# Emitting the ScalarE work of attention, LayerNorm and gate/up as one block per stage

### What does this kernel compute?

```python
x = hidden_states                                   # (2, 4096, 2048)
q, k, v = x @ Wq, x @ Wk, x @ Wv                    # 16 query heads, 4 key/value heads, 128 wide
scores  = q @ k.T / 128                             # each query sees itself and 511 tokens before it
attn    = softmax(scores) @ v
y1      = layernorm(x + attn @ Wo)
h       = silu(y1 @ Wg.T) * (y1 @ Wu.T)             # 8192 wide, W = (int - 128) * scale
out     = layernorm(y1 + h @ Wd.T)
```

### Which lines change?

In attention, in the squares of LayerNorm and in gate/up, the ScalarE instructions were emitted in one block per item, chunk or tile. Now one block per stage (per half of the tokens in LayerNorm) holds the loop. The semaphore counts that other engines wait for are worked out ahead, since their blocks are now written before or after it. The matmuls on the squares are put into one block in the same way. The instructions, their operands, waits and order on each engine are otherwise the same; LayerNorm's single-row operations stay as they were.

```diff
-            c_exp = [None] * NIT
+            c_exp = [ss0_attn + n + 1 for n in range(NIT)]
...
-                @block.scalar
-                def _(s, n=n):
-                    if n < NIT:
-                        if n == 0:
-                            s.wait_ge(sq, p0_sq)
-                        s.wait_ge(vv, c_msk[n])
-                        if n >= 2:
-                            s.wait_ge(tm, c_tD[n - 2])
-                        c_exp[n] = inc(
-                            s.activation(abv(probs_o + 640 * (n % 2), 640), scs[n % 2][:, :], AF.Exp,
-                                         bias=0.0, scale=1.0 / 128.0,
-                                         accum_out=sums_sb[:, 2 * (n % 2):2 * (n % 2) + 1]), "ss")
...
+            @block.scalar
+            def _(s):
+                s.wait_ge(sq, p0_sq)
+                for n in range(NIT):
+                    s.wait_ge(vv, c_msk[n])
+                    if n >= 2:
+                        s.wait_ge(tm, c_tD[n - 2])
+                    got = inc(
+                        s.activation(abv(probs_o + 640 * (n % 2), 640), scs[n % 2][:, :], AF.Exp,
...
-                    for k in range(KC):
-                        @block.scalar
-                        def _(s, k=k, tt=tt):
+                    @block.scalar
+                    def _(s, tt=tt):
+                        for k in range(KC):
                             if k >= 2:
                                 s.wait_ge(tm, c_smm[k - 2])
...
-                        @block.tensor
-                        def _(t, k=k):
+                    @block.tensor
+                    def _(t):
+                        for k in range(KC):
                             t.wait_ge(ss, c_sq[k])
...
-                        @block.scalar
-                        def _(s, i=i, ii=ii, tt=tt):
-                            s.wait_ge(tm, c_g[i][tt])
-                            if i >= 1:
-                                s.wait_ge(vv, c_h[i - 1][tt])
...
+                @block.scalar
+                def _(s, half=half):
+                    for i in range(32):
+                        ii = 32 * half + i
+                        for tt in range(2):
+                            s.wait_ge(tm, c_g[i][tt])
+                            if i >= 1:
+                                s.wait_ge(vv, c_h[i - 1][tt])
```

More of the change, by code:

```diff
@@ L257, in build_nc @@
             NIT = len(items)
+            ss0_attn = cnt["ss"]
             c_mm = [None] * NIT
             c_msk = [None] * NIT
-            c_exp = [None] * NIT
+            c_exp = [ss0_attn + n + 1 for n in range(NIT)]
             c_rec = [None] * NIT
@@ L350, in _ @@
                             ALU.mult, ALU.mult), "vv")
+            @block.scalar
[7 more added lines that the diff above has]
+                        s.activation(abv(probs_o + 640 * (n % 2), 640), scs[n % 2][:, :], AF.Exp,
+                                     bias=0.0, scale=1.0 / 128.0,
+                                     accum_out=sums_sb[:, 2 * (n % 2):2 * (n % 2) + 1]), "ss")
+                    assert got == c_exp[n]
             if debug and "attn" in dumps:
@@ L428, in _ @@
                         inc(last, "tm")
-                    c_sq = [None] * KC
-                    c_smm = [None] * KC
-                    for k in range(KC):
-                        @block.scalar
-                        def _(s, k=k, tt=tt):
+                    tm0_sq = cnt["tm"]
+                    c_smm = [tm0_sq + k + 1 for k in range(KC)]
+                    ss0_sq = cnt["ss"]
+                    c_sq = [ss0_sq + k + 1 for k in range(KC)]
+                    @block.scalar
+                    def _(s, tt=tt):
+                        for k in range(KC):
                             if k >= 2:
                                 s.wait_ge(tm, c_smm[k - 2])
-                            c_sq[k] = inc(
+                            got = inc(
                                 s.activation(sq_sb[:, 512 * (k % 2):512 * (k % 2) + 512],
@@ L439, in _ @@
                                              AF.Square), "ss")
-                        @block.tensor
-                        def _(t, k=k):
+                            assert got == c_sq[k]
+                    @block.tensor
+                    def _(t):
+                        for k in range(KC):
                             t.wait_ge(ss, c_sq[k])
[L444 to L447, removed]
+                            got = t.matmul(psS2[:1, :], onc_sb[:, :1],
+                                           sq_sb[:, 512 * (k % 2):512 * (k % 2) + 512],
+                                           start=(k == 0), stop=(k == KC - 1))
+                            assert inc(got, "tm") == c_smm[k]
                     tm_sums = cnt["tm"]
@@ L548, in build_nc @@
                 c_u = [None] * 32
-                c_sil = [[None, None] for _ in range(32)]
+                ss0_ffn = cnt["ss"]
+                c_sil = [[ss0_ffn + 2 * i + tt + 1 for tt in range(2)] for i in range(32)]
                 c_h = [[None, None] for _ in range(32)]
@@ L604, in _ @@
                             v.wait_ge(ss, c_sil[i][tt])
[L605 to L608, removed]
+                            v.wait_ge(tm, c_u[i])
                             c_h[i][tt] = inc(
@@ L614, in _ @@
                                                        ALU.mult, ALU.mult), "vv")
+                @block.scalar
[6 more added lines that the diff above has]
+                                s.wait_ge(vv, c_h[i - 1][tt])
+                            got = inc(
+                                s.activation(sq_sb[:, 512 * tt:512 * tt + 512],
+                                             psG[i % 2][:, 512 * tt:512 * tt + 512], AF.Silu,
+                                             bias=0.0, scale=scl_sb[:, ii:ii + 1]), "ss")
+                            assert got == c_sil[i][tt]
                 barrier()
```

### Where does the old version spend its time?

The page is one execution under the profiler, slowest core; times in us unless marked ns, Lnnn a source line. Parts: engine busy times, 40 slices in busy tenths (PEclk is TensorE's granted clock), DMA queues, the critical chain, the costliest instruction groups (busy, mean ns, idle before and its releaser), DMA issues.

```text
span 2960.6 us, 23991 instructions; the slowest of 8 cores (2929.8 to 2960.6 us)
## 1 busy us (share of the span) xinstructions
PE 2112.6 (71%) x9360; PEld 935.1 (32%) x9360; DVE 577.2 (19%) x996; ACT 682.7 (23%) x826; POOL 246.3 (8%) x345
## 2 busy tenths in 40 slices
PE   0799444444696448888888688868888886888841
PEld 0344233333341013333333233323333332333200
DVE  0111566666311330000000000000000000000033
ACT  0000455555204522222222000012222221000242
POOL 1000000000000001111111111111111111111000
PEclk9999555555698769899999899989999998999975
DMA  9242000000140037666666666566666665666202
GB/s 216 34 74 47 18 1 1 1 1 1 31 76 7 0 76 128 123 116 119 121 114 114 112 116 128 100 128 116 123 131 115 125 116 106 120 119 124 42 0 113
DMA packets 50208, 248.34 MB, mean 84 GB/s; under 512 B 5809, under 2 KB 7986, under 8 KB 37170
## 3 DMA queue, kind: packets, MB, share of 16 engines
q0 software_dynamic: 49232, 228.61, 42.3%
q1 hardware_dynamic: 866, 18.20, 1.7%
HBM read 366.32 MB, written 8.39 MB: 127 GB/s over the span
## 4 chain that ended last, share of the span: by engine, by line
PE 42%; DMA 28%; ACT 13%; DVE 8%; issue 5%; another core or an unknown queue 3%; POOL 1%; DVEq 0%; ACTq 0%; POOLq 0%; SPq 0%
DMA ab<-wu_is 11%; PE psG L577 10%; DMA ab<-negc 10%; PE psD L657 10%; PE psU L585 8%; DMA ab<-wd_os 6%; ACT L336 6%; PE psW L391 4%; PE psQ L190 4%; DVE sc L314 4%; ACT ab L336 3%; PE psS L425 2%; ACT L437 2%; DVE S_sb L509 1%
## 5 line engine op out<-in xcount | busy, mean ns | idle before, releaser
L577 PE MATMUL psG<-ab 128*128 128x512 bf16 x2048 | 510.9, 413 | 206.3 <-DMA ab<-wu_is 206.3
L657 PE MATMUL psD<-ab 128*128 128x512 bf16 x2048 | 475.2, 397 | 103.9 <-DMA ab<-wd_os 103.9
L585 PE MATMUL psU<-ab 128*128 128x512 bf16 x2048 | 452.5, 379 | 0.0
L598 ACT ACT_TABLE_LOAD x128 | 164.2, 1283 | 1164.8 <-PE psG L577 1164.8
L577 PEld LDWEIGHTS psG<-ab 128*128 128x128 bf16 x2048 | 211.8, 105 | 501.2 <-issue 301.1
L657 PEld LDWEIGHTS psD<-ab 128*128 128x128 bf16 x2048 | 206.4, 101 | 372.7 <-issue 152.9
L610 DVE SCALAR_TENSOR_TENSOR ab<-psU,scl_sb,sq_sb 128x512 bf16<-128x512 f32 x128 | 90.2, 747 | 1045.9 <-PE psU L585 1045.9
L336 ACT ACT_TABLE_LOAD x128 | 164.2, 1283 | 509.5 <-DVE sc L314 502.2
L585 PEld LDWEIGHTS psU<-ab 128*128 128x128 bf16 x2048 | 200.4, 98 | 241.6
L288 PE MATMUL pT<-Dm_sb,ab 128*128 128x128 bf16 x640 | 88.6, 303 | 255.8 <-DVE Dm_sb L347 255.8
L437 ACT ACT_TABLE_LOAD x64 | 82.1, 1283 | 496.3 <-DVE S_sb L667 295.9
(11 more groups left out here) (64 smaller groups left out, 1193.5 us busy)
## 6 DMA issues: line engine op xcount, KB each, us to landing
ab<-negc POOLq DMA_DIRECT2D x96, 1024.0 KB, 6.5
ab<-wg_is POOLq DMA_DIRECT2D x64, 512.0 KB, 7.2
ab<-wu_is POOLq DMA_DIRECT2D x64, 512.0 KB, 10.4
ab<-wd_os POOLq DMA_DIRECT2D x64, 512.0 KB, 8.9
ab<-wq_os POOLq DMA_DIRECT2D x16, 512.0 KB, 5.1
ab<-wo_os POOLq DMA_DIRECT2D x16, 512.0 KB, 5.2
ab<-x_all POOLq DMA_DIRECT2D x1, 6144.0 KB, 66.5
ab<-wv_ks POOLq DMA_DIRECT2D x16, 128.0 KB, 68.0
```

Source lines behind the costliest of these rows:

```text
L577: last = t.matmul(psG[i % 2][:, 512 * tt:512 * tt + 512], abv(wgu_o + 4096 * (i % 2) + 128 * k, 128), abv(y1_o + 1024 * k + 512 * tt, 512) ...
L585: last = t.matmul(psU[i % 2][:, 512 * tt:512 * tt + 512], abv(wgu_o + 4096 * (i % 2) + 2048 + 128 * k, 128), abv(y1_o + 1024 * k + 512 * t ...
L598: s.activation(sq_sb[:, 512 * tt:512 * tt + 512], psG[i % 2][:, 512 * tt:512 * tt + 512], AF.Silu, bias=0.0, scale=scl_sb[:, ii:ii + 1]), ...
L657: last = t.matmul(psD[o % 2][:, 512 * tt:512 * tt + 512], abv(wd_o + 4096 * (o % 2) + 128 * i, 128), abv(h_o + 1024 * i + 512 * tt, 512), ...
```

### How fast was the old version?

| | before |
|---|---|
| median of 3 runs | 2972.55 us (2965.13 to 2974.81) |
| profiled execution, time | 2962.1 us |
| profiled execution, span of its slowest core (core 3) | 2960.6 us |
| spans of the 8 cores | 2929.8 to 2960.6 us |
| PE / DVE / ACT / POOL busy | 71% / 19% / 23% / 8% |
| attention items on ACT | from 305.6 to 777 us, granted clock 0.50 |
| Square of LayerNorm (L437), duration | 0.63 us |
| PE idle before L577 and L657, for transfers | 206.3 and 103.9 us |

### Did it help?

The kernel now needs 4.2% less time.

The change made the kernel faster: the median went from 2971.38 us (10 runs) to 2842.97 us (10 runs), 128 us less. The ratio is 0.9578, with a 95% interval of 0.9551 to 0.9606. The medians here are over all executions, while every ratio leaves out those in which the cores of one die ran some per cent longer at a lower granted clock. The profiled execution took 2830.8 us, with spans of 2809.2 to 2829.3 us on the eight cores.

The account below looks back on a forecast made before the run. Bounds: a ring of engines handing on one tile in two stages, TensorE and weight transfers in gate/up. Attention 55 plus LayerNorm 50 makes 105 us off 2972.6, so 2868; predicted 2866 us, range 2795 to 2900.

Parts of the forecast that it names:

- One load per block: ScalarE: one table load per block; joining removes 127 of 128 in attention, 126 of 128 before Silu, 60 of 64 before Square.
- Attention gains only VectorE's idle time before the reciprocal, 0.46 us an item, 55 us in all: Attention: the reciprocal's 0.46 us idle time goes in each of 128 items, 59 us, less hand-over, say 55.
- less a little hand-over: Attention: a small deduction from 0.46 x 128 = 59 us, leaving say 55.
- The rest of the load is hidden behind VectorE's copies out of PSUM, of the value product pv and of the transposed probabilities pT: Attention: items shorten by less than 1.28 us, since VectorE must first copy pv and pT, ending at 503.20 us regardless.
- LayerNorm becomes paced by TensorE, 1.05 us a chunk, 50 us in all: LayerNorm: a Square's 1.94 us gives way to TensorE's 0.93, some 1.05 with waits; 56 x 0.9 = 50 us gained.
- Gate/up gains about 0: Gate/up: 128 loads lie in ScalarE's idle time before a TensorE result and nothing waits for Silu; about 0.
- The granted clock in attention may rise to 2.4 GHz: Attention: denser work lifts the clock from 1.2 GHz, items fall to about 2.7 us, some 70 us more; one in five.
- Weight streams shifted against each other in gate/up and down could give over 100 us back, ending near 2985 us: Gate/up and down: shorter early stages shift the cores' weight streams, a third more transfer idling; slower chance 0.02.
- 310 us idle time: Gate/up and down: time TensorE already idles for transfers; a third more was said to give over 100 us back.

### Why was the prediction right, and where its sizes were off?

The main cause: every separately emitted ScalarE block began with a table load of 1.28 us, and joining the blocks took away 313 of them. Of these 401.6 us on ScalarE about 131 us lay where other engines waited for it: 72 in attention, 59 in the LayerNorms, none that can be told from zero in gate/up. The forecast was 2866 us (105 us less), the result 2843 us (128 us less), within its range.

- "One load per block": right. 320 loads before the joined operations became 7. A Silu put ahead of every odd Exp inside the one block brought 128 loads back, and attention grew by 36.8 us, so in attention it is the load and not the block.
- "Attention gains only VectorE's idle time before the reciprocal, 0.46 us an item, 55 us in all": the mechanism was right, the size too small; it was 0.56 us an item, 72 us. With attention's Exp joined alone the stage lost the same 72 us. Without a wait the reciprocal starts 0.73 us after the copy of pT, before that copy's recorded end (0.81 us), where it had started 1.27 us after it: 0.54 us. From item to item the period fell from 3.68 us to 3.13 on five cores and 3.16 on three. The recorded idle time of 0.46 us left out the overlap of two instructions that follow each other directly, and "less a little hand-over" took off where something was to be added.
- "The rest of the load is hidden behind VectorE's copies out of PSUM, of the value product pv and of the transposed probabilities pT": right. After the change, another 0.54 us of work on ScalarE in each item changed attention by about 1 us, and 1.14 us changed it by 53 us, 0.41 an item: so some 0.73 us an item are free.
- "LayerNorm becomes paced by TensorE, 1.05 us a chunk, 50 us in all": right in kind; a chunk took 0.94 us (15.10 us for 16) against 1.94, and the two LayerNorms gave 59 us, 1.00 us for about 15 steps in each of four rounds where 0.9 us for 14 was forecast. The forecast added waits to TensorE's 0.93 us, and there are none: with two buffers the next square is ready in time. The joined TensorE blocks gave nothing; with them left separate the LayerNorms took the same 132.9 and 153.7 us. That it is the Square's load and not its block is read in LayerNorm from the trace before alone (1.28 of load, 0.63 of Square and 0.03 between them in each 1.94 us); no run parts the two there.
- "Gate/up gains about 0": right; with the Silu alone joined the ratio was 0.9973 (0.9939 to 1.0007).
- "The granted clock in attention may rise to 2.4 GHz": it did not. The windows of core 6 after the change, as those of core 3 before it, show 0.50 (1.2 GHz), with TensorE busy 92.49 of 170 us where it had been 80.91. Here is the row after: stretch, its length, then busy us of PE, PEld, DVE, ACT and POOL, granted clock, DMA share and GB/s.

```profile
330.00:500.00 170.00, 92.49 (x637) 64.80 (x648) 117.18 (x268) 42.93 (x108) 0.00 (x0) 0.50 0.00 1
```

- "Weight streams shifted against each other in gate/up and down could give over 100 us back, ending near 2985 us": they did not. (A third of the 310 us idle time named for it is 103 us, which by the forecast's own sum ends near 2970.) The gate/up and down stages had a median of 1691.7 us before and 1708.4 after, and 1695.6 to 1706.9 in the six variants profiled, with up to 50 us between the cores of one execution. One of them, the full change with 0.54 us more of ScalarE's work in each attention item, has the same early stages within a few us and took 1697.2. Whether a part of those 17 us is a real give-back stays open.

The two terms that were forecast too small, by 17 us in attention and 9 in the LayerNorms, make 26 us; the gain was 23 us more than the 105 of the forecast, and the rest is within what gate/up and down vary by.

### What carries over to other kernels?

Count the table loads against the activations in the profile. As many of one as of the other, on a line with a single function, was here the sign that each activation sat in a block of its own, and one loop in one block left one load. Then price a load only where it stands on the path: measure how long the next engine sits idle for ScalarE, add the overlap that two direct neighbours on that engine have, and expect nothing where ScalarE waits for a slower engine anyway. Where a chain of waits names an engine that you believe has slack, add a known length of work to it and see whether the stage moves.

### What did the runs show of the hardware?

- A table load held ScalarE for 1.28 us whether its function was the one in use (before) or another (Exp and Silu in turn), and the activation behind it started 1.29 to 1.30 us after the load's start (501.47 to 502.77 before, 452.77 to 454.06 with a Silu of one column ahead of every odd Exp). The Trainium skill, "ScalarE: Activation LUTs" (What ACT_TABLE_LOAD costs), gives about 1283 ns for the load and adds about 1380 ns for a drain at a switch to another set. The first number agrees with every load here. A drain does not show: in that kernel with Exp and Silu in turn, the load began 0.02 us after the read-out of the sums ended (450.25 + 0.19 to 450.46), and the Silu 0.02 us after the load (451.76).
- An Exp of 128x1240 from SBUF, recorded at 1.24 us, let the next one start after 1.14 us, and one of 128x512 (0.63 us) after 0.54 us: direct neighbours on ScalarE overlap by some 0.1 us, as VectorE's do by 0.08 us.
- Block boundaries on TensorE cost nothing that can be seen: 16 chunks of the LayerNorm sums took 15.10 us with joined blocks and with separate ones.
